# A wait for the last output transfer ahead of every expert tile, tile metadata kept by VectorE, and another start of the expert stage

**Profiler page.** The page is one execution under the profiler, slowest core; times in us unless marked ns, Lnnn a source line. Parts: engine busy times, 40 slices in busy tenths (PEclk is TensorE's granted clock), DMA queues, the critical chain, the costliest instruction groups (busy, mean ns, idle before and its releaser), DMA issues.

```text
span 1881.4 us, 30468 instructions
## 1 busy us (share of the span) xinstructions
PE 1775.5 (94%) x10966; PEld 1071.6 (57%) x10967; DVE 1064.1 (57%) x2110; ACT 641.5 (34%) x1370; POOL 525.6 (28%) x644
## 2 busy tenths in 40 slices
PE   5799999999999999999999999999999999939995
PEld 3665555564445754456544566445674456638885
DVE  6888888743665634455334454334552556736775
ACT  4655554432122322123311224121241112217774
POOL 1311222105886777700000000000000023144665
PEclk9799999999999999999999999999999999959998
DMA  8950000003221222200000000000000011534543
GB/s 262 335 196 2 2 2 2 1 2 120 68 62 50 79 79 79 73 6 1 2 1 0 1 1 2 1 1 1 1 1 1 12 46 57 194 109 78 92 77 57
DMA packets 74883, 101.41 MB, mean 54 GB/s; under 512 B 12653, under 2 KB 65704, under 8 KB 73458
## 3 DMA queue, kind: packets, MB, share of 16 engines
q1 hardware_dynamic: 49724, 49.17, 8.6%
q0 software_dynamic: 19008, 38.31, 8.3%
q10 hardware_dynamic: 6006, 12.01, 1.8%
HBM read 43.80 MB, written 56.66 MB: 53 GB/s over the span
## 4 chain that ended last, share of the span: by engine, by line
PE 73%; issue 13%; POOL 7%; ACT 2%; DVE 2%; DMA 1%; POOLq 1%; ACTq 0%; DVEq 0%
PE bank L1791 37%; PE bank L1815 26%; PE bank L1766 5%; POOL out L737 3%; PE bank L1841 3%; POOL slot_in L711 2%; POOL tick L736 1%; DMA xa<-in_x 1%; ACT stage L1484 1%; POOL rstd L703 0%; PE bank L1878 0%; ACT xa L1378 0%; ACT xa L1367 0%; DVE hot_key L991 0%; ACT picked L1374 0%
## 5 line engine op out<-in xcount | busy, mean ns | idle before, releaser
L1791 PE MATMUL bank<-adj,r_hi 128*128 128x512 fp8e4 (+4 forms) x2100 | 729.8, 352 | 0.0
L1791 PE MATMUL bank<-adj,r_lo 128*128 128x512 fp8e4 (+4 forms) x2016 | 701.9, 352 | 0.0
L1791 PEld LDWEIGHTS bank<-adj,r_hi 128*128 128x128 f16 x2100 | 205.5, 98 | 181.8 <-issue 0.5
L1791 PEld LDWEIGHTS bank<-adj,r_lo 128*128 128x128 f16 x2016 | 197.3, 98 | 172.9 <-issue 0.4
L869 DVE SCALAR_TENSOR_TENSOR m_lo<-bank,msg_unit,m_hi 128x512 f16<-128x512 f32 (+4 forms) x84 | 57.2, 682 | 260.9 <-ACT m_hi L1414 260.6
L1815 PE MATMUL bank<-x_hi,wht_hi 128*128 128x512 f16 (+4 forms) x504 | 177.3, 352 | 0.7 <-DVE m_lo L869 0.7
L1815 PE MATMUL bank<-m_hi,wct_hi 128*128 128x512 f16 (+4 forms) x504 | 177.3, 352 | 0.0
L1815 PE MATMUL bank<-m_hi,wct_lo 128*128 128x512 f16 (+4 forms) x504 | 177.3, 352 | 0.0
L1815 PE MATMUL bank<-m_lo,wct_hi 128*128 128x512 f16 (+4 forms) x504 | 177.3, 352 | 0.0
L1815 PE MATMUL bank<-x_hi,wht_lo 128*128 128x512 f16 (+4 forms) x504 | 177.3, 352 | 0.0
L1815 PE MATMUL bank<-x_lo,wht_hi 128*128 128x512 f16 (+4 forms) x504 | 177.3, 352 | 0.0
(11 more groups left out here) (346 smaller groups left out, 2980.2 us busy)
## 6 DMA issues: line engine op xcount, KB each, us to landing
slot_in<-fill_rows SPq DMA_DIRECT2D x2, 13520.0 KB, 65.6
x_rows<-in_L_ffn_W POOLq DMA_DIRECT2D x64, 256.0 KB, 3.1
ffn_scratch<-pair POOLq DMA_DIRECT2D x32, 256.0 KB, 2.6
ffn_w<-ffn_scratch ACTq DMA_DIRECT2D x8, 1024.0 KB, 13.2
slot_x<-slot_in SPq DMA_DIRECT2D x30, 260.0 KB, 2.8
xa<-in_x ACTq DMA_DIRECT2D x2, 1536.0 KB, 11.9
x<-in_x SPq DMA_DIRECT2D x1, 3072.0 KB
out<-x SPq DMA_DIRECT2D x4, 512.0 KB
```

The source lines that it names most:

```text
L1791: last = mm(bank[f][:, 0:n], r[:, q, f * P:(f + 1) * P], c, start=q == 0 and i == 0, stop=q == NT - 1 and i == len(todo) - 1)
```

**Timings so far.**

| what | before |
| --- | --- |
| median of three runs | 1885.07 us |
| the profiled execution: its own time | 1883.25 us |
| the profiled execution: span | 1881.4 us |
| mean granted clock of TensorE | 0.979 |
| span: PE / DVE / ACT / POOL busy | 94% / 57% / 34% / 28% |
| expert tiles, indirect output transfers | 29, 58 |
| 1744 to 1790 us (46.00 us): PE / DVE / ACT / POOL busy | 45.87 / 34.74 / 36.09 / 29.21 us |
| 1680 to 1708 us (28.00 us): PE busy, granted clock | 19.99 us, 0.83 |
| mean interval between second transfers of neighbouring tiles: 21 within an expert, 7 across a change | 5.68 us, 6.14 us |
| waits of GpSimd at a change of expert (turn_over, line 730) | 7, 11.0 us in all |
| 64 matmuls of line 2115: first and last start | 1678.9, 1684.1 us |
| first transpose of the expert stage, and the idle time before it | 1689.37 us, 5.01 us |

**Task.**

```python
x_flat = x.reshape(-1, D_MODEL)                      # 3125 x 256, after a layer norm
gate_logits = x_flat @ Wg + bg + bias
topk_vals, topk_idx = jax.lax.top_k(gate_logits, TOP_K)      # 2 of 8
topk_w = jax.nn.softmax(topk_vals, axis=-1)
combine = (jax.nn.one_hot(topk_idx, NUM_EXPERTS, dtype=x.dtype) * topk_w[..., None]).sum(axis=1)
h = jax.nn.relu(jnp.einsum('td,edh->teh', x_flat, W1) + b1)  # 256 -> 512
y = jnp.einsum('teh,ehd->ted', h, W2) + b2                   # 512 -> 256
out = jnp.einsum('ted,te->td', y, combine)
...
x = x + out
```

**Modification.** Four things change, all in the expert stage. GpSimd waits for the second transfer of the tile before (y_out1) ahead of the first transfer of every tile; the wait and the dummy operation at each change of expert go. The tile's metadata (node, second expert, exponential of the logit difference) is written to meta by VectorE in split_tile, from slot_x and from a small exp_now that ScalarE fills ahead of its copy xt_hi; before, ScalarE wrote all of it behind that copy. So meta_kept, which SyncE waits for before it loads slot_x again, now comes from VectorE. Ahead of the loop VectorE and ScalarE take the hidden values of tile 0 before the split of tile 1. TensorE's 64 matmuls on constant data, ahead of the first tile, go.

```diff
--- before.py
+++ after.py
@@ -350,6 +350,7 @@
         xt_lo = fb("xt_lo", [P, DT, TILE], F16)
         meta = fb("meta", [P, MAX_TILES + 2, TT, 3], F32)
         meta_now = fb("meta_now", [P, TT, 3], F32)
+        exp_now = fb("exp_now", [P, TT], F32)
         total = fb("total", [P, TT], F32)
         share = fb("share", [P, TT], F32)
         y_sum = fb("y_sum", [P, TT, D], F32)
@@ -357,7 +358,6 @@
         tick = fb("tick", [P, TT], F32)
         tock = fb("tock", [P, TT], F32)
         ended = fb("ended", [P, 1], F32)
-        turn_over = fb("turn_over", [P, NX], F32)
         h_hi = fb("h_hi", [P, HT, TILE], F16)
         skip_to(fb, "to_adj", at_adj)
         for e in range(NX):
@@ -725,14 +725,13 @@
             done = pool.alloc_register("pool_tiles")
             pool.reg_mov(done, 0)
             for e in range(NX):
-                if e:
-                    pool.wait_ge(sem("y_out1"), pool.snap(pool.snap(done) * 16 + 16))
-                    pool.tensor_tensor(turn_over[:, e:e + 1], valid[:], valid[:], ALU.mult)
                 with pool.Fori(0, counts[e]):
                     n = pool.snap(done)
                     for j in range(TT):
                         pool.wait_ge(sem("ticks"), TT * n + (j + 1))
                         pool.wait_ge(sem(f"y_ready{j}"), n + 2)
+                        if j == 0:
+                            pool.wait_ge(sem("y_out1"), pool.snap(n * 16 + 16))
                         pool.tensor_tensor(tick[:, j:j + 1], valid[:], valid[:], ALU.mult).then_inc(sem("ticks"), 1)
                         pool.indirect_dma_start(out[:], bass.IndirectOffsetOnAxis(ap=dest[j][:, 0:1], axis=0), slot_y[j][:], None,
                                                 bounds_check=N - 1, oob_is_err=False, compute_op=ALU.add).then_inc(sem(f"y_out{j}"), 16)
@@ -1275,9 +1274,12 @@
             v.tensor_scalar(tiles_of[:], tiles_i[:], TILE.bit_length() - 1, None, ALU.arith_shift_right).then_inc(sem("tiles_of"), 1)
 
             def split_tile(n):
+                kept = meta[:, bass.ds(n, 1), :, :].rearrange("p a j c -> p (a j) c")
                 dve.wait_ge(sem("tile_hi"), n + 1)
                 v.scalar_tensor_tensor(xt_lo[:].rearrange("p t n -> p (t n)"), bank[4][:], X2S, xt_hi[:].rearrange("p t n -> p (t n)"), ALU.mult, ALU.subtract)\
                  .then_inc(sem("xt_split"), 1)
+                v.tensor_copy(kept[:, :, 0:2], slot_x[:, :, D:D + 2])
+                v.tensor_copy(kept[:, :, 2], exp_now[:]).then_inc(sem("meta_kept"), 1)
 
             def hidden_lo(n):
                 for h in range(HT):
@@ -1291,7 +1293,6 @@
                 v.scalar_tensor_tensor(y_sum[:], bank[5][:].rearrange("p (j d) -> p j d", j=TT), out_unit[:, e:e + 1],
                                        out_bias[:, e:e + 1, :].broadcast_to([P, TT, D]), ALU.mult, ALU.add)\
                  .then_inc(sem("y_read"), 1)
-                dve.wait_ge(sem("meta_kept"), n + 2)
                 v.tensor_copy(meta_now[:], meta[:, bass.ds(n, 1), :, :].rearrange("p a j c -> p (a j) c")).then_inc(sem("dest_part"), 1)
                 dve.wait_ge(sem("dest_part"), DEST_OPS * n + 1)
                 v.tensor_scalar(total[:], meta_now[:, :, 2], 1.0, None, ALU.add).then_inc(sem("dest_part"), 1)
@@ -1311,8 +1312,8 @@
             dve.wait_ge(sem("tiles_of"), 1)
             counts = [dve.value_load(tiles_of[0:1, e:e + 1], min_val=1, max_val=CAP // TILE) for e in range(NX)]
             split_tile(0)
+            hidden_lo(0)
             split_tile(1)
-            hidden_lo(0)
             done = dve.alloc_register("dve_tiles")
             dve.reg_mov(done, 0)
             for e in range(NX):
@@ -1620,10 +1621,8 @@
 
             def tile_hi(n):
                 act.wait_ge(sem("turned"), n + 2)
-                kept = meta[:, bass.ds(n, 1), :, :].rearrange("p a j c -> p (a j) c")
+                a.activation(exp_now[:], slot_x[:, :, D + 2], ACT.Exp)
                 a.activation(xt_hi[:].rearrange("p t n -> p (t n)"), bank[4][:], ACT.Copy, scale=X2S).then_inc(sem("tile_hi"), 1)
-                a.activation(kept[:, :, 0:2], slot_x[:, :, D:D + 2], ACT.Copy)
-                a.activation(kept[:, :, 2], slot_x[:, :, D + 2], ACT.Exp).then_inc(sem("meta_kept"), 1)
 
             def hidden(e, n):
                 for h in range(HT):
@@ -1642,8 +1641,8 @@
             counts = [act.value_load(tiles_of[0:1, e:e + 1], min_val=1, max_val=CAP // TILE) for e in range(NX)]
             tile_hi(0)
             hidden(0, 0)
+            hidden_hi(0)
             tile_hi(1)
-            hidden_hi(0)
             done = act.alloc_register("act_tiles")
             act.reg_mov(done, 0)
             for e in range(NX):
@@ -2111,8 +2110,6 @@
             counts = [pe.value_load(tiles_of[0:1, e:e + 1], min_val=1, max_val=CAP // TILE) for e in range(NX)]
             for name, n in (("turned", 1), ("meta_kept", 1), ("xt_split", 1), ("h_act", HT), ("h_lo", HT), ("y_part", HT), ("y_read", 1), ("y_ready0", 1), ("y_ready1", 1), ("ticks", TT)):
                 mm(bank[6][:, 0:2], before[:], before[:, 0:2], start=True, stop=True).then_inc(sem(name), n)
-            for k in range(64):
-                mm(bank[6][:, 0:P], before[:], before[:], start=True, stop=True)
             pe.wait_ge(sem("ffn_in0"), 16)
             turn_tile(0)
             layer1(0, 0)
```

**Estimate beforehand.** The prediction took TensorE to set the pace within an expert before, and a GpSimd transfer-and-landing loop of 6.05 us a tile after. It summed 1885.1 + 7 (loop) + 2.6 (start) = 1895 us, range 1886 to 1911 us.

**Outcome.** New time over old: 1.0126, so slower.

| what | before | after |
| --- | --- | --- |
| median | 1884.16 us (4 runs, 1882.41 to 1887.17) | 1908.52 us (4 runs, 1906.22 to 1909.27) |
| the profiled execution: its own time, span | 1883.25 us, 1881.4 us | 1908.72 us, 1906.9 us |
| span up to the first transpose of the expert stage | 1689.4 us | 1693.1 us |
| first transpose to first output transfer ("start") | 19.0 us | 20.3 us |
| first to last output transfer ("loop") | 164.2 us | 184.7 us |

The changed kernel is slower: ratio 1.0126, 95% interval 1.0108 to 1.0143, some 24 us. The loop holds 20.4 us of the 25.5 us by which the two spans differ, the start 1.4 us. The 3.7 us ahead of the stage lie in code that the change doesn't touch.

A forecast was written before the change was run, and what follows sets the result against it.

The forecast's parts named there:

- What the wait costs: Expert-stage loop: GpSimd's landing wait ahead of every tile makes it 6.05 us against 5.80 us, 28 x 0.25 us, +7 us.
- a landing that keeps its median of 4.0 us: Alternative for the expert-stage loop: 4.0 + 0.7 + 2.0 = 6.7 us a tile and 1913 us; no chance of its own given.
- The small copies that "stay hidden": Expert-stage loop: VectorE's two new small copies and ScalarE's two lost ones stay hidden; nothing added to the sum.
- The start: Start of the expert stage: Exp's table load and four h_hi copies each delay once, together +2.6 us.
- The load of ScalarE's table for Exp: Start of the expert stage: Exp runs ahead of the transposed tile's copy, putting its 1.28 us table load before the first layer.
- The other half: Start of the expert stage: ScalarE makes four h_hi copies, 1.33 us, before tile 1, whose split the second matmul group awaits.
- the 64 warm-up matmuls are worth nothing: Ahead of the first tile: removing TensorE's 64 warm-up matmuls was given nothing, at most 2 us.
- TensorE as the bound of the loop before: Expert-stage loop before the change: TensorE, busy 45.87 of 46.00 us, sets the pace within an expert.

**Why the prediction was wrong.**

The forecast was slower, 1895 us, which is 10 us over before. The direction was right and the measured 1908.5 us lay inside its range, but the change cost 24 us, and the sum was wrong in two of its terms. The main cause of the slowdown is GpSimd's wait, ahead of every tile, for the landing of the output transfer before it: put alone into the kernel before, it cost 18.3 us.

**What the wait costs: mis-sized.** Each tile's result goes out in two transfers, and the prediction had found the loop: start of the second transfer, landing, next first transfer, next second transfer. It priced the loop at a change of expert, where the kernel before already waited, took 6.05 us a tile from it, and so +7 us. Alone in the kernel before, the wait made it 6.49 us a tile against 5.79 us, and the 18.3 us. The rows that carried the price were the wrong sample. At a change of expert the tile just sent is the last of its expert and partly empty: the second halves of these seven tiles hold 33, 0, 22, 0, 0, 0 and 96 rows of 128. In the trace before, GpSimd goes on 3.5, 2.8, 3.4, 2.8, 3.2, 2.9 and 3.6 us after it starts them. Inside an expert the changed kernel's GpSimd goes on after some 3.9 us. Its intervals between second transfers are 6.71 us inside an expert and 5.97 us across a change, and the prediction had taken the second sort, at 6.05 us, for all. With the transfers' bound set so that they move almost no rows, and every wait kept, landings had a median of 3.0 instead of 3.9 us, the interval was 5.73 us, and the kernel took 1884.6 us, no more than the kernel before takes with its rows. So 0.9 us in the median landing makes the difference between a loop of 5.73 us and one of 6.52 us. The prediction named this case, a landing that keeps its median of 4.0 us, with 1913 us, and preferred the rows of the boundaries to it.

The Trainium skill, "DMA: Bandwidth & Descriptors", section "Anatomy of one DMA — SWDGE (gpsimd) path", gives a transfer issued by GpSimd a fixed 2.0 us, mostly the wait for the last write's receipt, and its bytes at 436 GB/s. By the page's figures, an estimate, 128 rows of 1 KB would add 0.3 us to an empty transfer. The runs agree that most of a landing is there without rows (3.0 of 3.9 us), but the part without rows is 3.0 us here, counted from the start of the issuing instruction, and the accumulating rows add 0.9 us; the measurement decides.

**The small copies that "stay hidden": wrong.** The prediction put the metadata part, in which VectorE instead of ScalarE writes a tile's node numbers and weights, at nothing in the loop. It counted the copies that VectorE gains and ScalarE loses and not the semaphore that went with them. That semaphore frees slot_x, the one buffer of the next load. ScalarE signalled it right behind its copy xt_hi; VectorE signals it behind its split, and its split stands behind its own wait for the landing of an earlier output transfer. The metadata part alone cost 9.5 us, 6.12 us a tile. With no operation moved, and the load merely made to wait for VectorE's split too, the cost was 6.7 us. TensorE, which before never waits for slot_x inside the loop, does so in both, 5.4 and 5.1 us in all.

**How the parts add: not by the sum.** Wait, metadata and start alone cost 18.3, 9.5 and 3.0 us, 30.8 us together; the whole change costs 24.4 us. The two in the loop overlap: with both the interval is 6.52 us, with the wait alone 6.49 us. With the wait undone and the rest kept, 12.7 us were left, close to the 9.5 and 3.0 us of the other two parts. So behind the main cause, the wait, stands a second cost, 6.1 us a tile, from the metadata part. One end stays open: the whole change costs some 6 us more than the wait alone, of which the profiled executions show 0.9 us in the loop and 1.2 us in the start; another 2.1 us lie ahead of the stage, in code that the change doesn't touch.

**The start: near in size by luck, wrong in one reason.** The forecast was +2.6 us. The new start alone, which has no part in the metadata, measured +3.0 us (interval 1.1 to 4.9 us), and from the first transpose to the first output transfer the changed kernel's profile shows only +1.4 us. The load of ScalarE's table for Exp, 1.28 us, that was half of the forecast isn't on the path: in the changed kernel it runs at 1681.91 us, 11 us before slot_x is there. The other half holds: four h_hi copies ahead of tile 1 leave TensorE idle for 2.7 to 2.9 us instead of 1.6 us. What came in the table load's place, in three of four profiles, was the clock: with the new start alone TensorE came back from 2.81 us of idleness at 1.2 GHz, and from 2.90 us in two more kernels with this start, the changed one with its wait undone and the one whose transfers move almost no rows. In the changed kernel's profile, after 2.71 us, it stayed at 2.4 GHz. The Trainium skill, "TensorE: Matmul & The Clock Gate", section "HAM oscillation — how this bites in real kernels", describes a kernel in which the clock falls while TensorE waits some 3 to 5 us for data between bursts of matmuls. The traces agree that such a pause can cost the clock, and in three of four cases one of under 3 us did. That the 64 warm-up matmuls are worth nothing for layer 1 of tile 0 held: in the kernel before, with them, the clock rose 6.8 us after the first transpose, in the changed kernel 5.5 us after it.

**TensorE as the bound of the loop before: right.** It was busy for 45.87 of 46.00 us. After the change it is busy for 41.54 us of the same window, and the interval falls back to 5.7 us once the transfers move almost no rows.

**What to carry to other kernels.**

Price a wait that moves into a loop with the operations that it will wait for, at their full size. The few places where it stood already may be the light ones: tails, boundaries, partly filled tiles. And when a small operation changes engine, follow the semaphore that it carries: ask what the new engine waits for ahead of it, and whose buffer it frees. Between accumulating transfers into rows that may coincide a wait is needed (the Trainium skill, "DMA: Bandwidth & Descriptors", section "Rules for kernel authors", says that a write landing between an accumulate's read and its write is lost; no run here shows a loss), but in this kernel only a change of expert can bring a row back, and that is where the kernel before waited.

**What the runs showed of the hardware.**

An indirect accumulating transfer of GpSimd lands in a median of 3.0 us (2.7 to 3.2) when it moves almost nothing and 3.9 us (2.7 to 5.2) with the rows of this kernel, mostly 128 of 1 KB, counted from the start of the instruction that issues it, itself 1.55 us long in both. Pauses of TensorE of 2.81 to 2.90 us, begun 0.8 to 1.4 us after its clock had risen, were followed by matmuls at 1.2 GHz in three traces; in a fourth, after a pause of 2.71 us begun 2 us after the rise, and in the kernel before, after 1.59 us, the matmuls stayed at 2.4 GHz.
